# A graph network's message sums: additions spread over two chunks, products placed in one block

**Profile.** How to read it: one execution, slowest core, us unless ns; L and a number is a source line. 1 busy time by engine, 2 the same in 40 slices (tenths; PEclk the granted TensorE clock), 3 DMA queues, 4 the chain that set the end, 5 groups by cost and what they waited for, 6 DMA issues and landing times.

```text
span 7091.4 us, 181713 instructions
## 1 busy us (share of the span) xinstructions
PE 6983.4 (98%) x53960; PEld 6425.2 (91%) x53960; DVE 6722.1 (95%) x10317; ACT 5403.2 (76%) x15726; POOL 5272.4 (74%) x5527
## 2 busy tenths in 40 slices
PE   7999999999999999999999999999999999999999
PEld 6999999999999899999999999989999999999998
DVE  8999999999999899999999999989999999999998
ACT  7777777777777677777777777767777777777776
POOL 5777777777777677777777777767777777777775
PEclk9999999999999999999999999999999999999999
DMA  2221111111121122222221112111112221112111
GB/s 66 32 32 32 32 32 32 32 33 32 32 32 32 31 32 32 32 32 32 33 32 32 32 32 32 32 30 32 32 32 32 32 33 32 32 32 32 32 32 31
DMA packets 620032, 232.56 MB, mean 33 GB/s; under 512 B 431106, under 2 KB 619055, under 8 KB 619732
## 3 DMA queue, kind: packets, MB, share of 16 engines
q1 hardware_dynamic: 444596, 186.77, 10.2%
q0 software_dynamic: 175392, 45.25, 9.7%
HBM read 225.53 MB, written 5.94 MB: 33 GB/s over the span
## 4 chain that ended last, share of the span: by engine, by line
PE 81%; DVE 12%; issue 4%; DVEq 2%; DMA 0%; ACT 0%; POOL 0%; POOLq 0%; ACTq 0%
PE ps_p L545 68%; PE ps_g L574 9%; DVE picked L956 4%; PE ps_g L592 2%; DVE zxs L979 2%; DVE zxs L983 2%; DVE hots_b L897 2%; DVEq L1004 1%; PE ps_g L590 1%; DVE masks L950 0%; DVE place_hot L1000 0%; DVE x_all L1024 0%; PE ps_p L665 0%; PE ps_p L667 0%; PE ps_p L597 0%
## 5 line engine op out<-in xcount | busy, mean ns | idle before, releaser
L449 POOL DMA_INDIRECT zxs<-h_table,src_s x5481 | 5216.4, 952 | 1730.3 <-issue 1680.7
L545 PE MATMUL ps_p<-h_split,hots_a 125*128 125x400 f32 x18792 | 3621.1, 348 | 13.3 <-ACT hots_a L713 12.5
L545 PEld LDWEIGHTS ps_p<-h_split,hots_a 125*128 125x128 f32 x18792 | 3380.9, 188 | 15.2 <-issue 6.9
L545 PE MATMUL ps_p<-h_split,hots_b 125*128 125x400 f32 x12528 | 2491.8, 351 | 0.0
L545 PEld LDWEIGHTS ps_p<-h_split,hots_b 125*128 125x128 f32 x12528 | 2230.9, 188 | 175.9 <-issue 175.0
L713 ACT ACTIVATE hots_a<-fars 125x1536 fp32r<-125x1536 f32 x783 | 1165.0, 1488 | 1567.7 <-PE ps_p L545 1567.6
L721 ACT ACTIVATE onehot<-iota,fact_s 128x32 f32<-128x32 f32 x9396 | 2069.6, 309 | 3.7 <-DMA fact_s<-x_all 3.7
L956 DVE TENSOR_TENSOR picked<-ps_p,masks 128x1200 f32<-128x1200 f32 (+1 forms) x1566 | 1870.2, 1194 | 44.0 <-issue 10.2
L704 ACT ACTIVATE fars<-code_s,rowpart_neg 125x384 f32<-125x384 f16 x3132 | 1663.0, 604 | 17.1 <-DMA code_s<-code_table 16.8
L983 DVE TENSOR_TENSOR zxs<-ps_g,zxs 128x1536 f32<-128x1536 f32 x783 | 1376.4, 1758 | 104.5 <-DMA zxs<-h_table,src_s 7.6
L970 DVE TENSOR_REDUCE zxs<-picked 128x48 f32<-128x1200 f32 x783 | 1098.8, 1403 | 80.8
(11 more groups left out here) (117 smaller groups left out, 913.0 us busy)
## 6 DMA issues: line engine op xcount, KB each, us to landing
code_s<-code_table SPq DMA_DIRECT2D x783, 156.2 KB
zxs<-h_table,src_s POOLq DMA_INDIRECT x5481
attr_s<-in_edge_attr SPq DMA_DIRECT2D x783, 48.0 KB
src_s<-in_src SPq DMA_DIRECT2D x783, 6.0 KB
fact_s<-facts_table SPq DMA_DIRECT2D x780, 9.0 KB
facts_table<-x_all SPq DMA_DIRECT2D x1, 2349.0 KB, 7.6
g_sum<-in_dst SPq DMA_DIRECT2D x1, 1566.0 KB, 6.8
h_table<-zxs SPq DMA_DIRECT2D x12, 125.0 KB
```

The lines of the kernel that those rows point to most:

```text
L449: pool.indirect_dma_start(out=to, out_offset=None, in_=h_table, in_offset=bass.IndirectOffsetOnAxis(ap=rows[:, t:t + 1], axis=0)).then_inc ...
L545: last = mm(ps_p[:, bank, 0:PART * D], hot[:, m, k * P:(k + 1) * P], h_split[:, h, m, :], start=(m == 0 and h == 0), stop=(m == PARTS - 1 ...
```

**Timings so far.**

| | before |
|---|---|
| time, median of 3 | 7084.6 us (7083.65 to 7095.41) |
| profiled execution | 7093.21 us, span 7091.4 us |
| TensorE busy | 6983.4 us (98%) |
| VectorE busy | 6722.1 us (95%) |
| ScalarE busy | 5403.2 us (76%) |
| GpSimd busy | 5272.4 us (74%) |
| granted TensorE clock | 0.996 |
| `g_sum` additions, L1014 | 783, 281 ns each |
| `x_all` additions, L1024 | 783, 281 ns each |

**Reference program.**

```python
W = (edge_attr @ ew + eb).reshape(E, 16, 16)
msg = einsum('ei,eio->eo', h[src], W)
h = segment_sum(msg, dst, num_segments=12500) + h @ rw + rb
```

**Modification.** On TensorE, all three slots of a round are placed together at the end of slot 2, the features of each slot first and then the sums of h. On VectorE, the additions of a round are made in the next one: slot 0's between the multiply and the reduction of `picked_b_step` at j = 0, slot 1's and the first of `x_all` later at j = 0, slot 2's and the other two of `x_all` at j = 1. On ScalarE, the copy of the next chunk's features comes last in a step instead of before the distances.

```diff
--- before.py
+++ after.py
@@ -578,19 +578,23 @@
 
                 def place_step(r, j, first):
                     c = r * SLOTS + j
+                    if j < SLOTS - 1:
+                        return
+
                     pe.wait_ge(s_gcopy, c + 1 + done)
                     pe.wait_ge(s_place, c + 1 + done)
                     if not first:
-                        pe.wait_ge(s_add, c - SLOTS + 1 + done)
-                    if j == SLOTS - 1:
-
-                        if not first:
-                            pe.wait_ge(s_xadd, r + 1 + layer * ROUNDS)
-                        for i in range(SLOTS):
-                            mm(ps_g[i * GW:i * GW + D, j, G_X], g_copy[i][:, FD:ZW], place_hot[i][:],
-                               start=True, stop=True)
-                    mm(ps_g[:, j, G_FEAT], g_copy[j][:, 0:FD], place_hot[j][:], start=True, stop=True) \
-                        .then_inc(s_agg, 1)
+                        pe.wait_ge(s_add, r * SLOTS + done)
+                        pe.wait_ge(s_xadd, r + 1 + layer * ROUNDS)
+
+                    for i in range(SLOTS):
+                        last = mm(ps_g[:, i, G_FEAT], g_copy[i][:, 0:FD], place_hot[i][:], start=True, stop=True)
+                        if i < SLOTS - 1:
+                            last.then_inc(s_agg, 1)
+                    for i in range(SLOTS):
+                        last = mm(ps_g[i * GW:i * GW + D, j, G_X], g_copy[i][:, FD:ZW], place_hot[i][:],
+                                  start=True, stop=True)
+                    last.then_inc(s_agg, 1)
 
                 def root_step(q):
                     n = rows(q)
@@ -750,7 +754,6 @@
                     if later := ahead(r, j, last, 2):
                         far_step(*later, first and j + 2 < SLOTS)
                     if then := ahead(r, j, last, 1):
-                        edge_step(*then, first and j + 1 < SLOTS)
                         dist_step(*then, first and j + 1 < SLOTS)
                     if later:
 
@@ -768,6 +771,9 @@
                         nc.scalar.activation(x_sum[:, 0:EARLY_X], ones[0:X_ROWS, 0:1].to_broadcast([X_ROWS, EARLY_X]), ACT.Copy,
                                              scale=0.0).then_inc(s_zero, 1)
                     gcopy_step(r, j, first)
+                    if then:
+
+                        edge_step(*then, first and j + 1 < SLOTS)
 
                 if layer == 0:
                     far_step(0, 0, True)
@@ -975,6 +981,9 @@
                     if not (first and j == 0 and layer == 0):
                         dve.wait_ge(s_red_b, c + done)
                     mul_step(picked_b, slice(TRIPLE, PICKED), slice(TRIPLE, PICKED), s_mul_b)
+                    if j == 0 and not first:
+
+                        add_step(r - 1, 0, False)
                     dve.wait_ge(s_mul_b, c + 1 + done)
                     v.tensor_reduce(zx[j][:, TRIPLE:PICKED, FEAT, :], picked_b, AX.X, ALU.add).then_inc(s_red_b, 1)
 
@@ -1005,6 +1014,7 @@
                                           max_val=N, skip_runtime_bounds_check_because="a node's number")
 
                 def add_step(r, j, first):
+
                     c = r * SLOTS + j
                     base = base_of(c)
                     dve.wait_ge(s_agg, c + 1 + done)
@@ -1013,23 +1023,24 @@
                     at = g_sum[:, bass.ds(base, CW)]
                     v.tensor_tensor(at, at, ps_g[:, j, G_FEAT], ALU.add).then_inc(s_add, 1)
 
-                def x_add_step(r, first):
-
-                    bases = [base_of(r * SLOTS + i) for i in range(SLOTS)]
-                    dve.wait_ge(s_agg, (r + 1) * SLOTS + done)
-                    if not first:
-                        dve.wait_ge(s_xadd, r + 1 + layer * ROUNDS)
-                    for i in range(SLOTS):
-                        at = x_all[i * GW:i * GW + D, bass.ds(bases[i], CW)]
+                def x_add_step(r, slots, bases):
+
+                    for i in slots:
+                        base = bases[i] if bases else base_of(r * SLOTS + i)
+                        if i == slots[0]:
+                            dve.wait_ge(s_agg, (r + 1) * SLOTS + done)
+                            dve.wait_ge(s_xadd, r + 1 + layer * ROUNDS)
+                        at = x_all[i * GW:i * GW + D, bass.ds(base, CW)]
                         last = v.tensor_tensor(at, at, ps_g[i * GW:i * GW + D, SLOTS - 1, G_X], ALU.add)
-                    last.then_inc(s_xadd, 1)
+                    if i == SLOTS - 1:
+                        last.then_inc(s_xadd, 1)
 
                 def step(r, j, first, last):
                     then = ahead(r, j, last, 1)
                     picked_b_step(r, j, first)
                     form_step(r, j, first)
                     place_step(r, j, first)
-                    if first and j == 1:
+                    if first and j == SLOTS - 1:
 
                         dve.wait_ge(s_table, tables(layer))
                         if layer == 0:
@@ -1038,11 +1049,12 @@
                             dve.wait_ge(s_zero, 2)
                         else:
                             dve.wait_ge(s_cleared, layer * TURNS)
-                    if j:
-                        add_step(r, j - 1, first)
-                    elif not first:
+                    if j == 0 and not first:
+                        add_step(r - 1, 1, False)
+                        x_add_step(r - 1, range(1), None)
+                    if j == 1 and not first:
                         add_step(r - 1, SLOTS - 1, False)
-                        x_add_step(r - 1, False)
+                        x_add_step(r - 1, range(1, SLOTS), None)
                     if later := ahead(r, j, last, 2):
                         hot_b_step(*later, first and j + 2 < SLOTS, layer)
                     if then:
@@ -1056,8 +1068,10 @@
                 rounds(dve, step)
                 dve.wait_ge(s_bases, 1)
                 more = further_count(DVE)
-                add_step(ROUNDS - 1, SLOTS - 1, False)
-                x_add_step(ROUNDS - 1, False)
+                bases = [base_of((ROUNDS - 1) * SLOTS + i) for i in range(SLOTS)]
+                for i in range(SLOTS):
+                    add_step(ROUNDS - 1, i, False)
+                x_add_step(ROUNDS - 1, range(SLOTS), bases)
                 dve.wait_ge(s_add, done + CHUNKS)
                 dve.wait_ge(s_xadd, 1 + (layer + 1) * ROUNDS)
```

**Outcome.** Change in run time: +2.7%.

The changed kernel takes 7283.97 us (median of 4 runs, 7267.49 to 7288.11) against 7084.12 us before: a ratio of 1.0274, 95% interval 1.0255 to 1.0293. It is 199.9 us slower, 0.77 us in each of the 261 rounds.

The account below looks back on a forecast made before the run. It took TensorE and VectorE, both nearly full, to bound the round. Of 60 us above TensorE's own work it counted on saving 35: 7085 - 35 = 7050 us, 8 times in 10 between 7025 and 7095 us.

Parts of the forecast that it names:

- two full engines, TensorE and VectorE: In the middle of a layer, the repeated round of three chunks keeps TensorE and VectorE both nearly full.
- TensorE's placing is the same work in one block, so its 26.25 us stay.: On TensorE, placing in one block is unchanged work; without late starts at j=1 a round needs about 26.25 us.
- VectorE needs 0.15 to 0.3 us less a round: On VectorE, additions spread over j=0 and j=1, one filling the multiply-reduction wait, save 0.15 to 0.3 us a round.
- 35 us of the 60 us that lie above TensorE's own work: Over 261 rounds, 60 us exceed TensorE's own work; 35 should go, as VectorE at j=1 keeps little slack.
- The mean round of 26.47 us: Rounds before the change: 26.40 us, or 26.61 us for an estimated third passing through VectorE; mean 26.47 us.
- the 0.05 and 0.07 us named: TensorE's reduction at j=1 starts 0.05 us late and lasts 0.07 us over its usual 0.87 us, products coming just in time.
- ScalarE catches up after the later feature copy: On ScalarE, the feature copy waits for an addition, but over a microsecond idle a chunk should let it catch up.
- The rival named, loads between the additions at j=1 that hold up VectorE's products: Loads at j=1 and the waiting feature copy delay VectorE's products every round: 26.65 us, 7132 us; slower by over 0.2%: 0.16.

**Why the prediction was wrong.**

The main cause of the measured slowdown, 7284.0 us against 7084.1, is GpSimd. The prediction counted two full engines, TensorE and VectorE, and left out the third: its sum has no term for GpSimd, neither for its pace nor for a gather that gets longer. GpSimd issues 21 gathers a round, 0.94 us each with 0.30 us between them, 26.2 us of a round of 26.4. In the changed kernel one gather a round begins shortly ahead of or behind the start of the one-hots that VectorE writes at j=0, waits for them and mostly for the mask (for the next multiply) behind them, and then lasts 1.95 us. The round becomes 26.2 + 1.0 = 27.2 us, as measured (27.23 us in the median). With the stall left and the placing on TensorE put back as before, the kernel still took 7290.5 us, with 58% of its last chain on gathers and 27% on pauses between issues; with the same one-hots moved ahead of the additions and the placing put back, no gather past the start-up lasted over 1.3 us and it took 7098.3 us, beside 7092.2 us for the kernel before.

The Trainium skill's page "SBUF — State Buffer" says in its section "SBUF: two separate sides" that VectorE and GpSimd share a pair of ports under an exclusive lock, and that GpSimd can't write the descriptors of its transfers while a VectorE instruction holds it; its section "A bandwidth-pool intuition that's wrong (but worth ruling out)" puts the release at about 115 ns after that instruction's end. The trace agrees in part: 60 stalled gathers ended 0.12 to 0.13 us after the last one-hot, and 193 at 1.01 to 1.03 us, held through the mask too (with the mask ahead of the one-hots it was 0.82 us). But in the kernel before, a gather got in between the same four instructions and was done in 1.06 us. The traces show where it gets in, not why. Over all eleven kernels, take the gathers that begin 0.03 to 0.5 us behind the first one-hot. Where the placing one-hot, a `g_sum` addition and an `x_all` addition lead up to the one-hots 0.20 us apart, without a pause (with the mask between them in the run that moved it), 1109 of 1113 lasted over 1.3 us. In every other order none of 2590 did, also not where the one-hots follow a lone `g_sum` addition by 0.20 us, as at j=1 and j=2 of the kernel before (254 gathers, 1.17 us at most). So the missing pause alone doesn't do it; an `x_all` addition with no pause behind it, or the longer run of short instructions, would both fit, and no run separates them.

Step by step:

- "TensorE's placing is the same work in one block, so its 26.25 us stay." The work didn't grow: 1.01 us a round in the chain, against 1.20 us in the pieces of before (0.34, 0.42, 0.22 and 0.22 us). What failed is that VectorE lives off the order of that work: the selection at j=1 comes some 0.4 us later behind the block, while the spread additions bring VectorE there earlier; it pauses 0.6 us for it (0.24 us without the block), and, full as it is, never makes it up. In a kernel that gathers only six tiles of seven, undoing the block alone gave 7079.2 us instead of 7184.9; the block beside the moved additions, with all gathers and no stalls, made it 7222.0 us. The two causes don't add up, since the slower engine hides the other: either one undone alone leaves 7290.5 or 7222.0 us.
- VectorE needs 0.15 to 0.3 us less a round. Right in kind and size: with six gathers of seven the round is 26.84 us with 0.68 us of it waiting for the selection at j=1, so 26.2 us of work against 26.4 before.
- This saving gives 35 us of the 60 us that lie above TensorE's own work. It did not come. The mean round of 26.47 us was estimated well (26.47 us in the trace, with 79 of 257 rounds near 26.6 us or above, where a third was estimated), but 26.40 less the 0.05 and 0.07 us named is 26.28 us, not 26.25, which leaves 50 us above it. With the block undone and one gather of seven left out, the kernel took 7079.2 us, 0.9991 of the one before (0.9982 to 1.0001), a round of still 26.4 us. TensorE's late start moved from j=1 to j=2 (0.09 us on average, 0.13 before), VectorE now waits 0.23 us at j=1 for TensorE, and what one saves the other doesn't hand on.
- ScalarE catches up after the later feature copy. Right: with that copy moved alone the kernel before took 7083.1 us, and with all of the moved additions and the late copy, but neither block nor stall, it took 1.0008 of the time before (0.9998 to 1.0018).
- The rival named, loads between the additions at j=1 that hold up VectorE's products, was not what happened, though it forecast the right side, and its 7132 us lie 152 us below the measured time. Where five additions stand in one step each with its own load, those pauses do appear, 0.2 to 0.3 us each, and that kernel took 7334.0 us.

**What to carry to other kernels.**

Before a reordering, add up each engine's instructions with the gaps between them over one period, not its busy share: an engine at 74% busy whose gaps are all "issue" is full, and a stall of 1 us on it is a longer period. Moving work of VectorE past a fixed stream of gathers can make one of them wait for a whole run of instructions, so look for single instructions of double length, which a mean hides. Work put together in a block need not cost more on its own engine (here 1.01 us a round instead of 1.20), but can delay the one that consumes what comes behind it.

**What the runs showed of the hardware.**

- A run of four one-hot instructions on VectorE (f16 read and f32 written in SBUF, 1.12 us), with the mask behind it, can hold up a gather that GpSimd has begun until the run ends: 1.95 us instead of 0.94, and in one order of the instructions it does in nearly every round, in another in none.
- The stall locks in: shifting the one-hots by 0.2 us left 254 stalls. That GpSimd's delay shifts VectorE's next steps with it would explain this, and is argued, not shown.
- It goes the other way too. The one-hots of the kernel before took 1.29 us on average at j=0 instead of 1.12, and the placing one-hot of the changed kernel up to 0.53 us instead of 0.28, each beside a gather.
- An addition at a column that a register holds costs 0.2 to 0.3 us of pause on VectorE where its register load stands directly before it, and none that shows where the loads run under a longer instruction.
